# All gate/up weight blocks behind the first half of x, the other opening loads held until gate products are done

### Which function is being tuned?

```python
x = x + 0.5 * ffn(layernorm(x))
x = x + attn(layernorm(x))      # 16 heads of 128, causal, ALiBi, softmax over 1024 keys
x = x + 0.5 * ffn(layernorm(x))

def ffn(x):                     # x: (2, 1024, 256)
    x = fwht(x * SU_ug) / 64                        # Walsh-Hadamard over 256
    up, gate = x @ W_up.T * (Wscale_ug[:1024] * 64), x @ W_gate.T * (Wscale_ug[1024:] * 64)
    x = fwht(silu(gate) * up * SU_dp) / 64          # over 1024
    return x @ W_down.T * (Wscale_dp * 64)
```

### Which lines change?

SyncE now issues all five gate/up loads directly behind the two loads of x's first half. The load of x's second half waits for the second gate product, the down weights for the third, the row scales for the seventh, the first three attention weights for the seventh to ninth, and the bias table for the tenth. VectorE's list has the two statistics steps and the two apply steps of x's second half later (by two to three steps of hidden work), and `dn_sum` 0, 1 and 3 each behind a later hidden step. GpSimd's list has one pair in the other order. The lists of TensorE and ScalarE are the same.

```diff
 DVE_STEPS = [
     ("zeros",), ("ln1_stats", 0), ("ln1_apply", 0), ("consts",), ("ln1_stats", 1), ("ln1_turn", 0), ("ln1_apply", 1),
-    ("had1", 0), ("ln1_turn", 1), ("had1", 1), ("hid", 0), ("ln1_stats", 2), ("hid_lo", 0), ("hid", 1),
-    ("ln1_stats", 3), ("hid_lo", 1), ("hid", 2), ("ln1_apply", 2), ("ln1_apply", 3), ("hid_lo", 2), ("hid", 3),
-    ("dn_sum", 0), ("hid_lo", 3), ("hid", 4), ("ln1_turn", 2), ("hid_lo", 4), ("hid", 5), ("dn_sum", 1),
-    ("hid_lo", 5), ("hid", 6), ("had1", 2), ("hid_lo", 6), ("hid", 7), ("dn_sum", 2), ("hid_lo", 7), ("dn_sum", 3),
-    ("hid", 8), ("hid_lo", 8), ("hid", 9), ("dn_lo", 0), ("hid_lo", 9), ("hid", 10), ("fold_scale", 0),
+    ("had1", 0), ("ln1_turn", 1), ("had1", 1), ("hid", 0), ("hid_lo", 0), ("hid", 1), ("hid_lo", 1),
+    ("hid", 2), ("ln1_stats", 2), ("hid_lo", 2), ("hid", 3), ("ln1_stats", 3), ("ln1_apply", 2), ("hid_lo", 3),
+    ("ln1_apply", 3), ("hid", 4), ("hid_lo", 4), ("dn_sum", 0), ("hid", 5), ("ln1_turn", 2), ("hid_lo", 5),
+    ("dn_sum", 1), ("hid", 6), ("had1", 2), ("hid_lo", 6), ("hid", 7), ("dn_sum", 2), ("hid_lo", 7), ("hid", 8),
+    ("dn_sum", 3), ("hid_lo", 8), ("hid", 9), ("dn_lo", 0), ("hid_lo", 9), ("hid", 10), ("fold_scale", 0),
...
 POOL_STEPS = [
...
-    ("ug_lo", 2), ("ln1_rstd", 2), ("ug_lo", 3), ("ln1_rstd", 3), ("ug_lo", 4), ("dn_lo", 1), ("weight", "v", 0),
+    ("ug_lo", 2), ("ug_lo", 3), ("ln1_rstd", 2), ("ln1_rstd", 3), ("ug_lo", 4), ("dn_lo", 1), ("weight", "v", 0),
...
-            for n in range(3):
+            for n in range(len(UG_LOADS)):
                 load_ug(n)
+
+            def gate_blocks(n):
+                sp.wait_ge(ffn1.gate_done, n)
+
+            gate_blocks(2)
             sp.dma_start(xs[:, TT:KT, :].rearrange("p t d -> p (t d)"), late_x).then_inc(late_x_in, 16)
-            load_ug(3)
+            gate_blocks(3)
             sp.dma_start(raw_dn[:, :, :].rearrange("p j o -> p (j o)"), dn).then_inc(dn_in, 16)
-            load_ug(4)
+            gate_blocks(7)
             sp.dma_start(ws_rows[:, :], ws_dp).then_inc(ws_in, 16)
             for n in range(RAW):
+                gate_blocks(7 + n)
                 load_weight(n)
+            gate_blocks(7 + RAW)
             sp.dma_start(bias[:, :], c_bias).then_inc(bias_in, 16)
```

### What does the profiler show before the change?

How to read it: one execution, slowest core, us unless ns; L and a number is a source line. 1 busy time by engine, 2 the same in 40 slices (tenths; PEclk the granted TensorE clock), 3 DMA queues, 4 the chain that set the end, 5 groups by cost and what they waited for, 6 DMA issues and landing times.

```text
span 292.9 us, 4862 instructions; the slowest of 8 cores (291.5 to 292.9 us)
## 1 busy us (share of the span) xinstructions
PE 281.4 (96%) x1792; PEld 253.0 (86%) x1792; DVE 181.5 (62%) x434; ACT 141.7 (48%) x320; POOL 85.8 (29%) x90
## 2 busy tenths in 40 slices
PE   8799999999999979979999999999999999999996
PEld 3788888998899878969899999889988989899895
DVE  3769877708636666776646768547584666324543
ACT  2464547402572354766545566325654263604441
POOL 1674003031022205666147532106545132000000
PEclk9998999999999999989999999999999999999999
DMA  6990000094200003204022410001395001200001
GB/s 150 327 312 4 0 0 2 1 302 151 69 2 0 7 13 73 74 36 107 3 70 68 117 37 2 0 0 38 74 251 180 0 3 54 91 0 0 2 0 36
DMA packets 8390, 19.45 MB, mean 66 GB/s; under 512 B 1072, under 2 KB 1840, under 8 KB 7984
## 3 DMA queue, kind: packets, MB, share of 16 engines
q1 hardware_dynamic: 8080, 19.01, 22.1%
q10 hardware_dynamic: 288, 0.14, 0.3%
HBM read 16.53 MB, written 2.36 MB: 64 GB/s over the span
## 4 chain that ended last, share of the span: by engine, by line
PE 84%; DVE 6%; issue 5%; ACT 2%; DMA 1%; POOL 0%; POOLq 0%; ACTq 0%; DVEq 0%
PE bank L51 24%; PE bank L53 23%; PE bank L52 23%; PE bank L1031 5%; PE bank L1088 1%; PE bank L518 1%; PE bank L1192 1%; DVE p_t L1529 1%; DMA xs<-in_x 1%; PE bank L1077 1%; PE bank L1043 1%; PE bank L410 1%; DVE y L335 1%; PE bank L348 1%; DVE ln_stats L313 1%
## 5 line engine op out<-in xcount | busy, mean ns | idle before, releaser
L953 POOL TENSOR_TENSOR w_split<-w_raw,w_split 128x512 fp32r<-128x512 f32 x26 | 33.3, 1289 | 36.0 <-ACT w_split L1320 36.0
L959 POOL TENSOR_SCALAR prob<-prob,inv_sum 128x128 f32<-128x128 f32 (+7 forms) x32 | 24.1, 752 | 62.3 <-DVE inv_sum L1627 62.3
L1346 ACT ACTIVATE prob<-prob,minus_max 128x128 f32<-128x128 f32 (+7 forms) x32 | 24.8, 774 | 28.1 <-DVE minus_max L1517 28.1
L51 PE MATMUL bank<-keys,q_abs 128*128 128x512 f32 (+2 forms) x88 | 32.2, 366 | 0.9 <-DVE q_abs L1491 0.9
L1529 DVE TENSOR_TENSOR p_t<-bank,p_t 128x384 fp32r<-128x384 f32 (+3 forms) x48 | 24.0, 530 | 11.0 <-ACT p_t L1361 10.8
L53 PE MATMUL bank<-keys,q_abs 128*128 128x512 f32 (+2 forms) x88 | 30.7, 348 | 0.0
L52 PE MATMUL bank<-keys,q_abs 128*128 128x512 f32 (+2 forms) x88 | 30.6, 348 | 0.0
L51 PE MATMUL bank<-p_t,value 128*128 128x512 f32 (+2 forms) x80 | 29.7, 371 | 0.4 <-DVE p_t L1529 0.4
L1513 DVE TENSOR_SCALAR bank<-bank 128x512 f32<-128x512 f32 (+3 forms) x48 | 26.9, 560 | 3.9 <-PE bank L53 2.7
L53 PE MATMUL bank<-p_t,value 128*128 128x512 f32 (+2 forms) x80 | 28.8, 361 | 0.0
L52 PE MATMUL bank<-p_t,value 128*128 128x512 f32 (+2 forms) x80 | 28.8, 360 | 0.0
(11 more groups left out here) (186 smaller groups left out, 737.1 us busy)
## 6 DMA issues: line engine op xcount, KB each, us to landing
w_raw<-in_wo SPq DMA_DIRECT2D x8, 256.0 KB, 2.9
w_dn_spill<-q_abs SPq DMA_DIRECT2D x1, 2048.0 KB, 10.7
q_abs<-w_dn_spill SPq DMA_DIRECT2D x1, 2048.0 KB, 10.5
raw_ug<-in_ug SPq DMA_DIRECT2D x3, 512.0 KB, 10.7
w_raw<-in_wv SPq DMA_DIRECT2D x6, 256.0 KB, 3.7
w_raw<-in_wq SPq DMA_DIRECT2D x6, 256.0 KB, 3.1
w_raw<-in_wk SPq DMA_DIRECT2D x6, 256.0 KB, 2.9
raw_dn<-in_dn SPq DMA_DIRECT2D x1, 1024.0 KB, 12.8
```

What stands on the lines that cost most here:

```text
L51: nc.tensor.matmul(out, lhs[HI], rhs[HI], start=start, stop=False, **kw)
L953: nc.gpsimd.tensor_tensor(split(*a, LO), w_raw[:, n % RAW, :], split(*a, HI).bitcast(F32), ALU.subtract).then_inc(w_lo, 1)
L959: nc.gpsimd.tensor_scalar(row, row, inv_sum[:, u % KT:u % KT + 1], 1.0, ALU.mult, ALU.mult)\
L1346: nc.scalar.activation(row, row, ACT.Exp, scale=-1.0, bias=minus_max[:, g:g + 1], accum_out=row_sum[:, g:g + 1]).then_inc(exp_done, 1)
```

### How long did it take before?

| | |
|---|---|
| median of three runs | 295.69 us |
| the profiled execution, its own time | 294.67 us |
| its span, slowest core (all cores) | 292.9 us (291.5 to 292.9) |
| TensorE products busy | 281.4 us, 96% |
| VectorE / ScalarE / GpSimd busy | 181.5 / 141.7 / 85.8 us |
| share of the chain that ended last: TensorE | 84% |
| granted TensorE clock, mean of the cores | 0.989 to 0.992 |

### What did the forecast say?

TensorE was taken to bound the kernel where the change acts. Waits of 0.4 to 1.2 us at the transposes and about 0.5 us at the fold products made about +1.2 us: 296.8 us, slower by 0.4%, range 295.3 to 298.0.

### Faster or slower?

Run time went up by 1.2%.

The changed kernel takes 299.53 us where the kernel before takes 295.79 us beside it: 3.74 us more, a ratio of 1.0125 (95% interval 1.0102 to 1.0148). The direction was forecast, the size was not: 296.8 us was predicted, with 295.3 to 298.0 as the range. In the last pair of experiments every run of the kernel before had two or more cores at a granted clock near 0.90 (median 309.72 us), so those two kernels are compared with each other alone; experiments further up are each compared with the kernel before on their own chip.

The account below looks back on a forecast made before the run.

Parts of the forecast that it names:

- no product waits for a weight: TensorE from 17 us on: busy throughout, no step waits for a weight, so earlier gate/up weights have no wait to remove.
- VectorE's later statistics and apply steps: Transposes of x's second half: last apply ends at 30.7 us, TensorE wants them at 28.98 us; wait 0.4 to 1.2 us.
- the later last sum of the down weights: Behind block 8's hidden step: ScalarE's rounding about 1.1 us later, TensorE waits about 0.5 us at the fold products.
- The first step that failed: Last apply step beside GpSimd's last gate/up subtraction (2.38 us): twice the plain time, ending at 30.7 us instead of 30.0.
- The second step that failed: TensorE's waits at transposes and fold products: nothing behind them gives them back, so together about +1.2 us.
- The strongest way to the other side: 20.2 to 28.3 us: clock 1.00 instead of 0.82 gains 0.9 us; with near-zero waits 294.8 us; faster by over 0.2%: 0.15.

Follow-up runs that it names:

- last pair of experiments: The changed kernel unedited, and with six products on zeros in TensorE's wait at the transposes, on one chip: 299.21 us and 297.28 us.

### Why was the prediction right in direction and wrong in size?

**What was right.** The forecast said that no product waits for a weight, so that earlier weights bring nothing; that VectorE's later statistics and apply steps make TensorE wait at the transposes of x's second half; and that the later last sum of the down weights makes it wait again before the fold products. With the loads put back in their old order and the new lists kept, the kernel took 299.58 us, the changed kernel 299.53 us: the loads play no part that can be measured. With the last sum put back alone it took 298.93 us, 0.6 us less, with four times that spread over 2.0 us; the way from the Hadamard products to the first fold product was 0.74 us shorter (13.01 us for 13.75 us). About 0.5 us had been forecast, as a wait before the fold products; that wait itself is 0.17 us, and the rest of the 0.74 us lies ahead of it.

**The main cause.** The changed kernel takes 3.74 us more. One GpSimd step, the last gate/up subtraction, now runs from 28.45 to 30.79 us, right over VectorE's last apply step. The apply step takes 2.49 us instead of 0.72 us, TensorE stands idle for 1.98 us, and in five of eight cores its clock then falls to 0.50 for about 3 us. With that one step moved ahead the kernel took 297.06 us, and 299.58 us beside it without the move: 2.5 of the 3.74 us were gone.

**The first step that failed: the size of the apply step.** The forecast took the step under GpSimd as "twice the plain time", from four tiles that had taken 2.97 us, and so put its end at 30.7 us and the wait at 0.4 to 1.2 us. It is no factor. One tile was held until GpSimd's subtraction ended, and the others took their plain time. In the kernel before the first of the four tiles took 2.00 us (23.65 to 25.65 us, with the subtraction ending at 25.50 us), and the other three took 0.40 us each. In the changed kernel the first of the two tiles took 2.17 us and ended 0.15 us after the subtraction, and the second took 0.40 us. So the delay here was what was left of the subtraction when the tile started, and did not grow with the work of the step. The Trainium skill, "SBUF — State Buffer", section "Who interferes with whom", says that a VectorE instruction in one of the 2-port modes, which `tensor_scalar` can enter, contends with GpSimd for a shared pair of ports: whoever issues first has the pair for the whole instruction, and the other "fully blocks". This trace agrees: GpSimd had begun 0.32 us earlier, and the tile took 2.17 us where 0.40 us is the plain time. By the forecast's own times (statistics done at 27.9 us, then 0.69 us for the rstd step and 2.38 us for the subtraction) the release would have come at about 31.5 us and the wait at about 2 us, an estimate.

**The second step that failed: what a wait costs.** The forecast added waits as if a microsecond of idle TensorE cost a microsecond. In the changed kernel, behind the wait of 1.98 us, the granted clock of the slowest core is 0.50, which is the 1.2 GHz level, from 31.3 to 34.5 us. Side by side on one chip the changed kernel took 299.21 us, and 297.28 us with six products on zeros in the wait: on the core compared the second half of the transposes started at nearly the same time (31.06 and 31.21 us), the Hadamard products 1.37 us earlier, and no core had the half-speed stretch. In a core that has it, the way from the transposes to the Hadamard products is 7.59 us long, and 6.06 us in a core that has not (31.06 to 38.65 and 31.28 to 37.34 us). The Trainium skill, "TensorE: Matmul & The Clock Gate", Part 1, calls the halved clock the default state that activity releases; that filling the wait took the stretch away agrees with it.

**The strongest way to the other side** was that thinner traffic would keep the clock at 1.00 from 20 us on and bring 0.9 us. The size fits the traces: the products of 512 columns start 0.26 us apart at 0.81 and 0.23 us at 1.00, which makes 0.9 us over 8.1 us, an estimate. The held-back loads did move the fall to 0.81: it comes at 21.3 to 23.5 us instead of 20.3 to 21.1 us, and at 20.0 to 21.0 us with the loads in their old order. TensorE is 0.2 us ahead at the transposes on core 2 (28.64 against 28.86 us). But the low stretch lasts about as long as before and only ends later (on that core's die 15.2 us before and 15.1 us after, the half-speed part included), and the kernel takes the same time with the loads in their old order.

**The sum as measured.** 2.5 us for the GpSimd step over the apply step, about 1.55 us of it wait (1.98 less the 0.43 us that remains without it) and the other 0.9 us or so, by difference, the clock; 0.6 us for the last sum; together 3.1 of 3.74 us. With both undone, on a chip where the clock stood higher, the kernel was still slower than before by 1.0 us (ratio 1.0033), and 0.9 us of wait at the transposes is seen there, behind the later statistics and apply steps. The three add up to 4.1 us, 0.4 us more than the whole, so they are not quite separate, or one of them is too large by that.

**What stays open.** The share of the clock differs between readings: 1.9 us by the filled wait, about 0.9 us by the sum above. A part of that is the clock which the half-speed stretch replaces. In the profile of the changed kernel the way from the second half of the transposes to the Hadamard products is 8.01 us with the stretch and 6.88 us without it on the die that was at 0.81 (cores 0 to 3), and 7.65 and 6.07 us on the other die, which had come back to 1.00: 1.1 and 1.6 us. When the wait was filled no core was at 0.81. The remaining 0.3 to 0.4 us of the 1.9 us have no place in the traces read here.

The same fall happens a second time, near 131 to 138 us, behind 0.61 and 1.33 us of idle time that the kernel before has too. It is seen in six of eight cores of the changed kernel's profile and in two of before's. Where it falls, 1.3 to 1.5 us go; since the slowest core of both profiles has it, its part in the 3.74 us is probably small, but no run took it away.

### What carries over to other kernels?

When a step is put later, look at what will run on GpSimd at its new time: a scaling or normalising step of VectorE under a long GpSimd subtraction ended only after it (2.49 us for 0.72 us of work), and moving the GpSimd step ahead gave back 2.5 us; it then held a small step (1.00 us for 0.17 us of work) that TensorE was not waiting for. What counted here was how long the GpSimd step still had to run when the VectorE step started, and not how long the VectorE step was. Price a new wait of TensorE of about 2 us at up to twice its length, because the clock behind it can fall by half, core by core. Where the wait can't be removed, a fill that is shorter than the wait can pay: six products on zeros, 1.50 us long, gave back 1.9 us, and twelve, 3.37 us long, gave back nothing.

### What did the runs show of the hardware?

- The clock fell to the 1.2 GHz level after only 1.98 us without a product, with four transposes before it and four behind it. It did so in five of eight cores in one run of the changed kernel, and in four of eight in another, where the wait was 2.3 us; the other cores had the same wait and no fall. The slowest core decides the time, so a fall in some cores was enough. The second place is seen here, on core 2 of after (idle time behind `minus_max` and `p_t`, then the clock by stretch):

```profile
131.49 0.68 PE L1015 MATMUL bank<-first_keys,first_abs 128*128 128x128 f32 x4 [0.61 <-DVE minus_max L1524]
133.50 1.50 PE L1038 MATMUL bank<-mats,prob 128*128 128x128 f32 x6 [1.33 <-DVE p_t L1536]
...
133.50:137.50 4.00, 4.00 (x21) 4.00 (x22) 1.74 (x7) 2.04 (x6) 3.18 (x3) 0.57 0.17 62
137.50:150.00 12.50, 12.46 (x84) 11.26 (x83) 9.44 (x23) 8.05 (x24) 4.15 (x6) 1.00 0.22 65
```

- A clock of 0.81 was granted on both dies from 20 to 25 us on, for 7 to 15 us, in the profiles of the kernel before, of the changed kernel, and of the runs with the GpSimd step moved, with the old load order, with the last sum put back and with twelve products in the wait. In the profiles of both runs with six products, of the run with both moves undone and of the changed kernel beside the filled one it was absent, also on the chip that had shown it; the kernel before took 294.36 us on the other chip instead of 295.62 us. It began 1 to 3 us later in the changed kernel than in the kernel before.
- A GpSimd subtraction of 128x1024 held one VectorE tile of the apply steps, and only one: 2.00 us in the kernel before and 2.17 us in the changed kernel for a tile of 0.40 us, both ended 0.15 us after the subtraction. A VectorE step of two elements a partition was held as well: 1.00 us for 0.17 us, ended 0.03 us after the subtraction.
- Not every VectorE step suffered under GpSimd: the statistics step of 0.74 us took 0.74 us beside the moved subtraction as well (23.35 us, with GpSimd at work from 23.00 to 25.38 us).
